# First-layer bias written into PSUM by ScalarE, and first-layer pairs dealt between the last gate sums of a step

## The edit

In the steps behind the first, ScalarE copies the bias, held as float32 on all partitions, into a PSUM bank as soon as `relu_lo` of the pair before in this bank is done, and the first layer's products accumulate on it; its two bias products are gone. The first step keeps them. At the end of a step, the pairs 0 to 9 of the next step alternate with single gate sums of the last window, on all three engines. Ten pairs instead of eleven come ahead of the messages; pairs 10 and 11 come between the two halves of the messages of window 0, and pair 12 in the midst of the second half. Two products onto banks 2 and 3 clear them once, ahead of the first fill.

```diff
+def step_end(s):                       # VectorE
+    g = USES * s + USES
+    for k in range(2):
+        relu_lo(g + 2 * k, 2 * k)
+        relu_lo(g + 2 * k + 1, 2 * k + 1)
+        gate_op(s, NW - 1, 0, k)
+    relu_lo(g + 4, 4)
+    relu_lo(g + 5, 5)
+    for k in range(2, 5):
+        gate_op(s, NW - 1, 0, k)
+    relu_lo(g + 6, 6)
+    relu_lo(g + 7, 7)
+    for k in range(5, GATE_OPS):
+        gate_op(s, NW - 1, 0, k)
+    gate_op(s, NW - 1, 1, 0)
+    relu_lo(g + 8, 8)
+    relu_lo(g + 9, 9)
+    for k in range(1, GATE_OPS):
+        gate_op(s, NW - 1, 1, k)
+    state_lo(s, NW - 1)
...
+def b1_fill(t, u):                     # ScalarE
+    m = min(2, NT - 2 * u)
+    if u >= 2:
+        act.wait_ge(sem("relu_lo"), USES * t + u - 1)
+    elif t is not SECOND:
+        act.wait_ge(sem("relu_lo"), USES * t - u)
+    a.activation(bank[2 + u % 2][:, 0:m * D].rearrange("p (k d) -> p k d", d=D), b1_all[:].broadcast_to([P, m, D]), ACT.Copy)\
+     .then_inc(sem("bias_set"), 1)
+
+def late_relu(s):
+    relu_hi(USES * s + EARLY, EARLY)
+    b1_fill(s, USES - 1)
+    relu_hi(USES * s + EARLY + 1, EARLY + 1)
+    relu_hi(USES * s + USES - 1, USES - 1)
+
+def step_end(s):
+    t, g = s + 1, USES * s + USES
+    for k in range(2):
+        relu_hi(g + 2 * k, 2 * k)
+        relu_hi(g + 2 * k + 1, 2 * k + 1)
+        b1_fill(t, 2 * k + 2)
+        b1_fill(t, 2 * k + 3)
+        gate_act(s, NW - 1, 0, k)
+    relu_hi(g + 4, 4)
+    relu_hi(g + 5, 5)
+    b1_fill(t, 6)
+    b1_fill(t, 7)
+    relu_hi(g + 6, 6)
+    gate_act(s, NW - 1, 0, 2)
+    relu_hi(g + 7, 7)
+    b1_fill(t, 8)
+    b1_fill(t, 9)
+    gate_act(s, NW - 1, 1, 0)
+    relu_hi(g + 8, 8)
+    relu_hi(g + 9, 9)
+    for k in range(1, 3):
+        gate_act(s, NW - 1, 1, k)
+    state_hi(s, NW - 1)
...
 def relu_sum(t, u, again=""):          # TensorE
+    filled_in = not first and not again
...
-    if not first and (not isinstance(t, int) or USES * t + u >= 2):
+    if filled_in:
+        pe.wait_ge(sem("bias_set"), USES * t + (max(u, 1) + 1 - USES))
+    elif again and USES * t + u >= 2:
         pe.wait_ge(sem(again + "relu_lo"), USES * t + u - 1)
...
-    for k in range(m):
+    for k in range(0 if filled_in else m):
         last = mm(o[:, k * D:(k + 1) * D], ones_h[:], b1_rows[:], start=k == 0, stop=False, skip_group_check=True)
...
+def step_end(s, t):
+    for k in range(3):
+        relu_sum(t, 2 * k)
+        relu_sum(t, 2 * k + 1)
+        gate_sum(s, NW - 1, 0, k)
+    gate_sum(s, NW - 1, 0, 3)
+    for k in range(2):
+        relu_sum(t, 6 + 2 * k)
+        relu_sum(t, 7 + 2 * k)
+        gate_sum(s, NW - 1, 1, k)
+    gate_sum(s, NW - 1, 1, 2)
+    gate_sum(s, NW - 1, 1, 3)
...
 def first_half(s, exact):
-    for u in range(FILL_B, EARLY):
-        relu_sum(s, u)
     pe.wait_ge(sem("relu_lo"), USES * s + EARLY)
-    mm(bank[0][:, 0:2], ones_h[:], b1_rows[:, 0:2], start=True, stop=True)
+    mm(bank[0][:, 0:2], ones_h[:], ones_h[:, 0:2], start=True, stop=True)
     messages(s, 0, 0, 0, late_tile, exact)
-    messages(s, 0, 1, 0, late_tile, exact)
-    for u in range(EARLY, USES):
-        relu_sum(s, u)
+    relu_sum(s, EARLY)
+    relu_sum(s, EARLY + 1)
+    messages(s, 0, 1, 0, late_tile // 2, exact)
+    relu_sum(s, USES - 1)
+    messages(s, 0, 1, late_tile // 2, late_tile, exact)
     pe.wait_ge(sem("relu_lo"), USES * s + USES)
-    mm(bank[3][:, 0:2], ones_h[:], b1_rows[:, 0:2], start=True, stop=True)
+    mm(bank[7][:, 0:2], ones_h[:], ones_h[:, 0:2], start=True, stop=True)
     messages(s, 0, 0, late_tile, NT, exact)
     messages(s, 0, 1, late_tile, NT, exact)
...
-                    for u in range(FILL_A):
-                        relu_sum(s + 1, u)
-                    gates(s, NW - 1, 0)
-                    for u in range(FILL_A, FILL_B):
-                        relu_sum(s + 1, u)
-                    gates(s, NW - 1, 1)
+                    step_end(s, s + 1)
```

More of the change, by code:

```diff
@@ L62 @@
 USE_WIN = [max(w for w in range(NW) if WIN_T0[w] <= min(2 * u + 1, NT - 1)) for u in range(USES)]
-EARLY = max(u for u in range(USES) if USE_WIN[u] < NW - 1) + 1
-FILL_A = sum(USE_WIN[u] < 3 for u in range(USES))
-FILL_B = EARLY
 FUSED_WIN = [max(w for w in range(NW) if FUSED_COL[w] <= min(2 * u + 1, NT - 1) * P + P - 1) for u in range(USES)]
-FUSED_A = sum(FUSED_WIN[u] < NW - 3 for u in range(USES))
-FUSED_B = sum(FUSED_WIN[u] < NW - 1 for u in range(USES))
+EARLY = sum(max(USE_WIN[u], FUSED_WIN[u]) < NW - 1 for u in range(USES))
+assert EARLY == 10 and USES == 13
 RELU_BUILD = 9
@@ L139, in gnn_ffn @@
         wht = [gb(f"wht_{p}", [P, DT, G3], F16) for p in ("hi", "lo")]
-        b1_rows = gb("b1_rows", [P, D], F16)
+        b1_all = gb("b1_all", [P, 1, D], F32)
         ones_h = gb("ones_h", [P, P], F16)
@@ L222, in gnn_ffn @@
         smalli = bb("smalli", [P, 16], I32)
+        b1_rows = bb("b1_rows", [P, D], F16)
         b1_col = bb("b1_col", [P, DT], F32)
@@ L258, in gnn_ffn @@
         filled = lb("filled", [P, NX], F32)
-        tiles_f = lb("tiles_f", [P, NX], F32)
-        tiles_i = lb("tiles_i", [P, NX], I32)
         tiles_of = lb("tiles_of", [P, NX], I32)
@@ L265, in gnn_ffn @@
         eid_far = lb("eid_far", [P, 4, NX], F32)
+        tiles_f, tiles_i = logit[:, 0, :], eid_far[:, 0, :].bitcast(I32)
         bg_sum = lb("bg_sum", [P, 1, NX], F32)
@@ L729, in _ @@
             v.tensor_copy(b1_rows[0:1, :], bank[5][0:1, 0:D])
+            v.tensor_copy(b1_all[:, 0, :], bank[5][:, 0:D])
             link(v.tensor_copy(b1_rows[32:33, :], bank[5][32:33, 0:D]))
@@ L898, in _ @@
             dve.wait_ge(sem("deg_done"), TURNS)
[L899 to L907, removed]
+            step_end(FIRST)
             slow = read_slow_flag(dve)
@@ L961, in _ @@
                 state_lo(FIRST, NW - 1, "re_")
-                for u in range(FILL_B):
+                for u in range(EARLY):
                     relu_lo(USES + u, u, "re_")
@@ L967, in _ @@
             with dve.Fori(1, LAST) as s:
-                for u in range(FILL_B, USES):
+                for u in range(EARLY, USES):
                     relu_lo(USES * s + u, u)
@@ L979, in _ @@
                 msg_lo(s, NW - 1, 1)
-                for u in range(FILL_A):
-                    relu_lo(USES * s + USES + u, u)
-                gates(s, NW - 1, 0)
-                for u in range(FILL_A, FILL_B):
-                    relu_lo(USES * s + USES + u, u)
-                gates(s, NW - 1, 1)
-                state_lo(s, NW - 1)
+                step_end(s)
             def over_experts(col, nt):
@@ L1232, in _ @@
             state_hi(FIRST, NW - 2)
+            act.wait_ge(sem("ring_clear"), 2)
+            b1_fill(SECOND, 1)
+            b1_fill(SECOND, 0)
             msg_hi(FIRST, NW - 1, 1)
[L1234 to L1242, removed]
+            step_end(FIRST)
             slow = read_slow_flag(act)
@@ L1265, in _ @@
                 state_hi(FIRST, NW - 1, "re_")
-                for u in range(FILL_B):
+                for u in range(EARLY):
                     relu_hi(USES + u, u, "re_")
+                act.wait_ge(sem("re_relu_lo"), USES + EARLY)
+            b1_fill(SECOND, EARLY)
+            b1_fill(SECOND, EARLY + 1)
             act.wait_ge(sem("stage_free"), NSL // 2)
@@ L1278, in _ @@
             with act.Fori(1, LAST) as s:
-                for u in range(FILL_B, USES):
-                    relu_hi(USES * s + u, u)
+                late_relu(s)
+                b1_fill(s + 1, 1)
+                b1_fill(s + 1, 0)
                 for f in range(DT):
@@ L1290, in _ @@
                 msg_hi(s, NW - 1, 1)
[L1291 to L1297, removed]
+                step_end(s)
+                b1_fill(s + 1, EARLY)
+                b1_fill(s + 1, EARLY + 1)
             def x2_columns(w):
@@ L1309, in load_weights @@
                 act.dma_start(ffn_w[e][:].bitcast(F32), ffn_dram[e]).then_inc(sem(f"ffn_in{e}"), 16)
-            for u in range(FILL_B, USES):
-                relu_hi(USES * LAST + u, u)
+            late_relu(LAST)
             for f in range(DT):
@@ L1475, in relu_sum @@
                     pe.wait_ge(sem("relu_lo"), u - 3)
-                if not first and (not isinstance(t, int) or USES * t + u >= 2):
+                if filled_in:
+                    pe.wait_ge(sem("bias_set"), USES * t + (max(u, 1) + 1 - USES))
+                elif again and USES * t + u >= 2:
                     pe.wait_ge(sem(again + "relu_lo"), USES * t + u - 1)
-                if fused and u < 2:
-                    pe.wait_ge(sem("stage_full"), NSL)
-                    pe.wait_ge(sem("deg_done"), TURNS)
                 if t is FIRST and again:
@@ L1483, in relu_sum @@
                 elif t is not FIRST:
-                    pe.wait_ge(sem(again + "state_lo"), (0 if again else NW * t) + (FUSED_WIN if fused else USE_WIN)[u] + 1)
-                for k in range(m):
```

(24 more changed lines are left out.)

## The computation

```python
for _ in range(6):
    h = jnp.maximum(node_feats @ W1.T + b1, 0.0) @ W2.T + b2
    msg = jax.ops.segment_sum(h[src], dst, num_segments=n_nodes)
    gx = msg @ W_ih.T + b_ih
    gh = node_feats @ W_hh.T + b_hh
    xr, xz, xn = jnp.split(gx, 3, axis=-1)
    hr, hz, hn = jnp.split(gh, 3, axis=-1)
    r = jax.nn.sigmoid(xr + hr)
    z = jax.nn.sigmoid(xz + hz)
    n = jnp.tanh(xn + r * hn)
    node_feats = (1.0 - z) * n + z * node_feats
```

## Baseline

| what | value |
|---|---|
| median of 3 runs | 2048.14 us (2046.22 to 2049.36) |
| profiled execution: time, span | 2045.75 us, 2043.7 us |
| TensorE (PE) busy | 1864.3 us, 91% of the span |
| VectorE (DVE) busy | 1104.2 us, 54% |
| ScalarE (ACT) busy | 575.3 us, 28% |
| share of TensorE in the chain of work that ended last | 69% |

### One profiled run, no edit

How to read it: one execution, slowest core, us unless ns; L and a number is a source line. 1 busy time by engine, 2 the same in 40 slices (tenths; PEclk the granted TensorE clock), 3 DMA queues, 4 the chain that set the end, 5 groups by cost and what they waited for, 6 DMA issues and landing times.

```text
span 2043.7 us, 30436 instructions
## 1 busy us (share of the span) xinstructions
PE 1864.3 (91%) x10923; PEld 1118.3 (55%) x10924; DVE 1104.2 (54%) x2615; ACT 575.3 (28%) x1183; POOL 335.9 (16%) x454
## 2 busy tenths in 40 slices
PE   2769999999799999999999999999999999929996
PEld 2645555555344574445744457444574455629996
DVE  6867888864144652444524445234452456635775
ACT  0234444432021231122311223112231112216663
POOL 1011111100355500000000000000000013143665
PEclk7789999999899999999999999999999999959998
DMA  8930000000443300000000000000000001463543
GB/s 261 336 131 1 1 1 1 1 1 1 138 140 134 129 22 2 1 1 1 1 2 1 1 1 1 2 1 1 1 1 1 11 32 60 182 263 66 84 77 53
DMA packets 73943, 109.43 MB, mean 54 GB/s; under 512 B 11774, under 2 KB 64809, under 8 KB 72516
## 3 DMA queue, kind: packets, MB, share of 16 engines
q1 hardware_dynamic: 50526, 49.36, 7.7%
q0 software_dynamic: 18368, 38.09, 7.4%
q10 hardware_dynamic: 4902, 20.01, 2.4%
HBM read 43.59 MB, written 65.05 MB: 53 GB/s over the span
## 4 chain that ended last, share of the span: by engine, by line
PE 69%; issue 14%; POOL 6%; DVE 6%; ACT 2%; DMA 1%; POOLq 0%; SPq 0%; ACTq 0%; DVEq 0%
PE bank L1514 35%; PE bank L1538 24%; PE bank L1551 4%; PE bank L1491 4%; POOL out L584 3%; POOL slot_in L561 2%; POOL tick L583 1%; PE bank L1402 1%; DMA x_kept<-x_lo 1%; PE bank L1486 1%; DVE hot_key L852 1%; ACT stage L1204 1%; DVE r_lo L767 1%; DVE xa L723 0%; ACT m_hi L1177 0%
## 5 line engine op out<-in xcount | busy, mean ns | idle before, releaser
L1514 PE MATMUL bank<-adj,r_hi 128*128 128x512 fp8e4 (+4 forms) x2100 | 732.0, 352 | 0.0
L1514 PE MATMUL bank<-adj,r_lo 128*128 128x512 fp8e4 (+4 forms) x2100 | 732.0, 352 | 0.0
L1514 PEld LDWEIGHTS bank<-adj,r_hi 128*128 128x128 f16 x2100 | 205.7, 98 | 188.1 <-issue 1.4
L1514 PEld LDWEIGHTS bank<-adj,r_lo 128*128 128x128 f16 x2100 | 205.6, 98 | 188.1 <-issue 1.3
L774 DVE SCALAR_TENSOR_TENSOR m_lo<-bank,msg_unit,m_hi 128x512 f16<-128x512 f32 (+4 forms) x84 | 57.2, 682 | 280.9 <-ACT m_hi L1177 280.9
L1538 PE MATMUL bank<-x_hi,wht_hi 128*128 128x512 f16 (+4 forms) x504 | 177.4, 352 | 0.8 <-DVE m_lo L774 0.5
L1538 PE MATMUL bank<-m_hi,wct_hi 128*128 128x512 f16 (+4 forms) x504 | 177.3, 352 | 0.0
L1538 PE MATMUL bank<-m_lo,wct_hi 128*128 128x512 f16 (+4 forms) x504 | 177.3, 352 | 0.0
L1538 PE MATMUL bank<-m_hi,wct_lo 128*128 128x512 f16 (+4 forms) x504 | 177.3, 352 | 0.0
L1538 PE MATMUL bank<-x_lo,wht_hi 128*128 128x512 f16 (+4 forms) x504 | 177.3, 352 | 0.0
L1538 PE MATMUL bank<-x_hi,wht_lo 128*128 128x512 f16 (+4 forms) x504 | 177.3, 352 | 0.0
(11 more groups left out here) (288 smaller groups left out, 2918.5 us busy)
## 6 DMA issues: line engine op xcount, KB each, us to landing
slot_in<-fill_rows SPq DMA_DIRECT2D x2, 13520.0 KB, 68.7
ffn_scratch<-pair POOLq DMA_DIRECT2D x32, 512.0 KB, 3.2
ffn_w<-ffn_scratch ACTq DMA_DIRECT2D x8, 2048.0 KB, 16.1
x_rows<-in_L_ffn_W POOLq DMA_DIRECT2D x32, 256.0 KB, 3.9
slot_x<-slot_in SPq DMA_DIRECT2D x30, 260.0 KB, 3.3
xa<-in_x SPq DMA_DIRECT2D x1, 3072.0 KB
x<-in_x ACTq DMA_DIRECT2D x1, 3072.0 KB
out<-x SPq DMA_DIRECT2D x4, 512.0 KB
```

The lines of the kernel that those rows point to most:

```text
L1514: last = mm(bank[f][:, 0:n], r[:, q, f * P:(f + 1) * P], c, start=q == 0 and i == 0, stop=q == NT - 1 and i == len(todo) - 1)
```

## On the chip

Run time went down by 2.2%.

| kernel | median us | runs (us) | ratio to before, 95% interval |
|---|---|---|---|
| before | 2047.93 | 2046.22 to 2049.36, n 4 | 1 |
| changed | 2001.88 | 2000.70 to 2005.49, n 4 | 0.9778 [0.9761, 0.9795] |

The changed kernel is 46 us faster.

What follows compares the result with a forecast made beforehand. The prediction took TensorE to bound the kernel: 13.7 us of bias products and waits of 8.8, 7.0 and 4.9 us sum to 34.4 us, less about 1 us for fill and clearing products, giving 2014.5 us, range 2007 to 2027.

Steps and rivals of the forecast that it cites:

- The bias products: TensorE's stream, steps behind the first: 125 of 150 bias products go, at 0.11 us each, 13.7 us.
- The waits that were forecast to go: TensorE, around the first layer at step ends: waits of 8.8, 7.0 and 4.9 us vanish.
- the 9.8 us of issue behind the branch and the loop's jump: TensorE behind the branch and the loop: 9.8 us of issue were to stay.
- The price of a wait: TensorE's step ends: removed waits entered the sum at their idle times, 8.8, 7.0 and 4.9 us.
- what was set aside for the fill: ScalarE's in-order fill, some 0.6 us a pair: about 1 us left for it, with the two clearing products.
- The risk that was named: 65 pairs each wait for ScalarE's fill: 78 us lost against 34 won, about 2092 us; chance of slower 0.05.

## Looking back

### Why the prediction was wrong

**What the change was worth.** The kernel takes 2001.88 us in place of 2047.93, ratio 0.9778. TensorE was the bottleneck, and the change gave it 125 bias products less and step ends with no wait inside them. The largest part is the order of work. With the new order and the bias products put back the kernel took 2014.78 us, ratio 0.9846 to its own runs of before, so the order makes about 1.5 of the 2.2 per cent, and the fill (ScalarE's copy of the bias into the bank) the other 0.7.

**The bias products: right.** The prediction put them at 13.7 us, 125 times the 0.11 us between two starts. Putting them back cost 0.0068 of 2047.9, 13.9 us (12.9 us between the medians themselves), and 2.8 us a step against 25 x 0.109 = 2.7. The distance of two starts in the stream (0.109 us) was the right price for a product of this shape; its mean duration in the profile, 281 ns, is two and a half times that. The Trainium skill, "TensorE: Matmul & The Clock Gate", section "Wait — 56ns, not 53.3ns?", gives the distance of two starts as the columns over 2.4 GHz plus about 2.5 ns at the high clock, and the columns over 1.2 GHz at the low one. Worked out from that as an estimate, 256 columns take 109 and 213 ns, and the traces agree with both (0.109 in the stream, 0.21 behind the long waits).

**The waits that were forecast to go: right.** The 8.8, 7.0 and 4.9 us ahead of TensorE (for a subtraction of VectorE, for the state of the last window, and ahead of the last messages of window 0) are all 0.0 in the changed kernel, and the 9.8 us of issue behind the branch and the loop's jump stayed at 9.9, as forecast.

**The price of a wait: wrong, and this is the step that failed.** The prediction took each removed wait for the idle time in its row, 20.7 us together, and so came to 34.4 us with the products. From the flag's sum, with which the first step end begins, to the first tile of the expert layer the change acts, and there the traces differ by 42.1 us. What hung on those waits, and fell with them, has three parts:

- The pace behind a long wait. In the first step end of the kernel before, waits of 2.35 and 6.97 us stood ahead of two pairs (a pair is two node tiles of the first layer, 14 products), and the 14 products of each then started 0.21 us apart and not 0.11, the half level of the clock:

```profile
499.99 0.61 PE L1486 MATMUL bank<-b_rows,ones_h 128*128 128x256 f16 x2 [2.35 <-DVE r_lo L767]
500.39 0.42 PE L1491 MATMUL bank<-w1t_hi,x_hi 128*128 128x256 f16 x1
500.60 0.42 PE L1491 MATMUL bank<-w1t_lo,x_hi 128*128 128x256 f16 x1
...
516.86 0.59 PE L1486 MATMUL bank<-b_rows,ones_h 128*128 128x256 f16 x2 [6.97 <-DVE x_lo L826]
517.24 0.42 PE L1491 MATMUL bank<-w1t_hi,x_hi 128*128 128x256 f16 x1
517.46 0.42 PE L1491 MATMUL bank<-w1t_lo,x_hi 128*128 128x256 f16 x1
```

  That is 28 products by 0.10 us, 2.9 us. With only the pair behind the 6.97 us moved to a later place, this stretch fell from 49.6 to 39.5 us: 7.0 for the wait and 2.95 for the pair at the low pace; with the pair at the full pace (1.5 us) it would have been 41.1.
- The end of a matmul. A row's idle time begins at the modelled end of the matmul before, 0.27 us behind its start, while in a stream the next one starts 0.11 us behind it. So a wait costs 0.16 us more than it shows, 1.8 us for the eleven waits of the forecast:

```profile
1520.82 0.27 PE L1491 MATMUL bank<-w1t_hi,x_lo 128*128 128x256 f16 x1
1522.69 0.39 PE L1486 MATMUL bank<-b_rows,ones_h 128*128 128x256 f16 x2 [1.61 <-DVE r_lo L767]
```

  From start to start these are 1.87 us, 1.76 more than in the stream, where the row says 1.61.
- Hand-overs too short for a row. Between 1506.64 and 1506.88 (the last product of one pair, the bias of the next) no idle time is shown, but 0.24 us passed in place of 0.11. Such places add to about 0.3 us a step end, 1.4 us in all.

A fourth part was in no term of the sum: four short waits for a message's low part, 1.1 us in the rows and 1.7 from start to start, went as well. Together these are 7.8 us on top of the 34.4, 42.2 in all, so the removed waits were worth 28.5 us where 20.7 had been put down. In the loop alone, 21.2 us were forecast and 25.7 measured.

The forecast missed the measured gain by 12.6 us. The 7.8 us are the greater part of that, and 1.0 us is what was set aside for the fill and not needed. The rest is no effect that these runs tie to the change: 2.5 us are the distance between the two profiled executions and the medians (43.5 us between the spans, 46.0 between the medians), and 1.4 us lie outside the steps, where the stretch from the first expert tile to the end is 3.0 us shorter in this trace and the stretch up to the flag's sum 1.6 longer. In that last stretch the granted clock of its first 25 us was 0.77 before and 0.88 changed, behind a wait of 14.5 and of 14.7 us for the same transfer; why it rose sooner stays open.

```profile
1836.50:1861.50 25.00, 20.75 (x135) 20.13 (x136) 9.13 (x32) 12.17 (x31) 2.27 (x3) 0.77 0.13 33
```

```profile
1796.00:1821.00 25.00, 20.60 (x156) 19.80 (x157) 11.03 (x39) 13.75 (x34) 3.86 (x4) 0.88 0.23 48
```

**The risk that was named: right in kind, and averted by the order.** The prediction feared that ScalarE's fill, as a third link behind relu and subtraction, would free the banks too late. With the fill kept but the pairs run together as before, that is what happened: TensorE waited 26.5 us for fills and the kernel took 2037.32 us. The nearest kernel with the bias products on TensorE and the pairs run together, that of before with one pair moved to a later place, took 2032.07 us, 5 us less, though it has 13.7 us of products more; the two also differ in where two other pairs run, so the 5 us are not the fill's alone. With a gate sum of 1.6 us behind every two pairs, TensorE never waits for one of the 65 fills. So fill and dealing are not two gains that add: with the dealing the fill gains about 13 us, and without it its waits cost more than the products that it saves.

**The view that misleads.** TensorE's busy share is 91% before and 92% after, while the time fell by 2.2%; by that figure almost nothing happened. The Trainium skill, "Perfetto Trace Analysis", section "Identifying the Most-Contended Engine", says that the busy share of matmuls is not a good measure of how close a kernel is to the roofline. The traces agree in this: a bias product is drawn with 0.28 us and takes 0.11 us of the stream, and hand-overs of 0.24 us count as busy. Here the starts of the matmuls, and the idle rows with what hangs on them, carried the reading.

### What to carry to other kernels

Price a removed wait of TensorE from start to start, against the pace of the stream, and look at the pace of the products behind it; the idle time in the row was the lower bound here. Work moved to an idle engine adds a link to the chain that frees a buffer: count that chain against the time until the buffer is next needed, and put other independent work of the bottleneck in between, here one gate sum for two pairs. ScalarE's busy share of 30% was the same where the fills came in time and where TensorE waited 26.5 us for them.

### What the runs showed of the hardware

Waits of 1.61 us left TensorE at its full pace (0.11 us between the products behind them), while one of 2.35 us (first step end, before) was followed by 14 products 0.21 us apart. In the kernel with the fill and without the dealing, four waits of 2.67 or 2.68 us went three ways. Behind two of them the products slowed after one or two, and behind the third after seven, 15 or 16 products each time; behind the fourth, which ends at 760.71, all ran at the full pace. The granted clock was 1.00 from 760.7 to 764.0 and 0.53 from 1011.7 to 1015.3, behind one of the other three. So a wait of this length can cost more than its own time, and its length alone does not tell whether it will; what does stays open.
